# One PSUM bank written beside every item of the order, shared bank pairs, and down tiles in two banks

**Profiler page.** The page is one execution under the profiler, slowest core; times in us unless marked ns, Lnnn a source line. Parts: engine busy times, 40 slices in busy tenths (PEclk is TensorE's granted clock), DMA queues, the critical chain, the costliest instruction groups (busy, mean ns, idle before and its releaser), DMA issues.

```text
span 925.8 us, 16132 instructions
## 1 busy us (share of the span) xinstructions
PE 904.9 (98%) x6259; PEld 400.1 (43%) x6259; DVE 634.0 (68%) x1044; ACT 473.2 (51%) x640; POOL 297.3 (32%) x510
## 2 busy tenths in 40 slices
PE   7999999999999999999999999999999999999998
PEld 5556445544544454323445322234532222345445
DVE  7995346768879877888977887788777771352221
ACT  3562342133257332787332598873359999741340
POOL 4767362233136430132513011143301101433240
PEclk9999999999999999999999999999999999999999
DMA  8000060051000050000015000000000000000000
GB/s 281 1 1 1 1 114 1 1 100 17 1 2 1 1 107 9 1 1 2 1 46 69 25 1 2 2 1 1 1 24 2 1 1 2 1 1 1 24 1 23
DMA packets 19819, 20.24 MB, mean 22 GB/s; under 512 B 3104, under 2 KB 18464, under 8 KB 19744
## 3 DMA queue, kind: packets, MB, share of 16 engines
q1 hardware_dynamic: 18096, 17.77, 8.7%
q10 hardware_dynamic: 1648, 1.44, 0.5%
HBM read 12.78 MB, written 6.29 MB: 21 GB/s over the span
## 4 chain that ended last, share of the span: by engine, by line
PE 90%; DVE 5%; ACT 2%; issue 2%; POOL 1%; DMA 0%; ACTq 0%; DVEq 0%; POOLq 0%
PE ps L1253 13%; PE ps L1044 13%; PE ps L1073 12%; PE ps L1046 12%; PE ps L1045 12%; PE ps L1206 8%; PE ps L1234 7%; PE ps L1074 6%; ACT inter L655 2%; PE ps L1031 1%; PE ps L1177 1%; DVE sg L976 1%; DVE sg L979 1%; PE ps L1218 1%; PE ps L1157 1%
## 5 line engine op out<-in xcount | busy, mean ns | idle before, releaser
L655 ACT ACTIVATE inter<-ps 128x1024 f32<-128x1024 f32 (+3 forms) x320 | 267.2, 896 | 122.0 <-PE ps L1234 120.3
L979 DVE TENSOR_REDUCE sg<-ps 128x2 f32<-128x1024 f32 (+3 forms) x211 | 210.4, 1029 | 35.0 <-PE ps L1206 20.4
L529 POOL TENSOR_TENSOR inter<-wreg,inter 128x512 f16<-128x512 f32 x112 | 130.1, 1168 | 210.8 <-ACT inter L634 210.6
L671 ACT ACTIVATE wreg<-ps,gelu_in 128x512 f32<-128x512 f32 x100 | 68.7, 687 | 226.6 <-PE ps L1046 226.6
L539 POOL TENSOR_SCALAR_AFFINE_SELECT inter<-inter 128x128 f32<-128x128 f32 x256 | 67.6, 295 | 329.7 <-ACT inter L655 329.5
L1073 PE MATMUL ps<-wd,inter 128*128 128x512 f16 x512 | 169.9, 380 | 0.0
L976 DVE TENSOR_REDUCE sg<-ps 128x1 f32<-128x512 f32 (+3 forms) x218 | 128.4, 634 | 33.9 <-PE ps L1206 22.7
L1253 PE MATMUL ps<-inter,v 128*17 128x512 f32 (+3 forms) x1280 | 145.2, 533 | 0.2 <-DVE sg L979 0.2
L1074 PE MATMUL ps<-wd,inter 128*128 128x256 f16 x512 | 139.6, 273 | 0.0
L842 DVE SCALAR_TENSOR_TENSOR wreg<-ps,kappa,wreg 128x512 f32<-128x512 f32 x116 | 86.5, 746 | 71.0 <-PE ps L1046 67.7
L1234 PE MATMUL ps<-qreg,kreg 50*128 50x512 f16 (+3 forms) x640 | 104.1, 350 | 5.0 <-ACT inter L655 2.8
(11 more groups left out here) (137 smaller groups left out, 893.2 us busy)
## 6 DMA issues: line engine op xcount, KB each, us to landing
qk_split<-oT SPq DMA_DIRECT2D x4, 1024.0 KB, 4.1
kreg<-qk_split SPq DMA_DIRECT2D x24, 128.0 KB, 4.4
qreg<-qk_split SPq DMA_DIRECT2D x24, 128.0 KB, 7.2
xres<-in_L_attn_x SPq DMA_DIRECT2D x3, 512.0 KB, 8.8
out_x<-xres SPq DMA_DIRECT2D x3, 512.0 KB, 3.0
kreg<-in_L_ffn_gate_W_packed SPq DMA_DIRECT2D x4, 256.0 KB, 5.8
kreg<-in_L_ffn_up_W_packed ACTq DMA_DIRECT2D x4, 256.0 KB, 7.2
kreg<-in_L_ffn_down_W_packed SPq DMA_DIRECT2D x1, 1024.0 KB, 9.9
```

The lines of the kernel that those rows point to most:

```text
L529: pool.tensor_tensor(inter[:, 1, u, :], prod_ring[:, u % 3, :], inter[:, 0, u, :], ALU.subtract).then_inc(s_inter, 1)
L655: act.activation(p_slot(pair)[:, :, 0:w // EDGE, :], ps[:, 512 * b:512 * b + 1024].rearrange("p (a k q) -> p a k q", a=2, q=EDGE)[:, :, 0: ...
L979: dve.tensor_reduce(m_part[:, r, part, col:col + 9:8], both[:, :, 0:width], AX.X, ALU.max).then_inc(s_slot_read, 1)
```

**Timings so far.**

| | before |
|---|---|
| median of 3 runs | 927.32 us (926.95 to 927.6) |
| span of the profiled execution | 925.8 us |
| TensorE matmul busy | 904.9 us, 98% |
| VectorE busy | 634.0 us, 68% |
| ScalarE busy | 473.2 us, 51% |
| GpSimd busy | 297.3 us, 32% |
| granted TensorE clock | full speed in every slice |

**Reference program.**

```python
def ffn(x):
    Wg, Wu, Wd = dequant(gate), dequant(up), dequant(down)
    gate = x @ Wg.T
    up = x @ Wu.T
    gelu = tanh(0.7978845608028654 * (gate + 0.044715 * gate ** 3)) * gate * 0.5 + gate * 0.5
    return (gelu * up) @ Wd.T

def attention(x):
    q, k, v = split(x @ w_project.T)               # 16 heads of 16
    att = softmax(where(causal, -1e9, q @ k.T / 4))
    return (att @ v) @ w_out.T

x = x + 0.5 * ffn(layernorm(x))
x = x + attention(layernorm(x))
x = x + 0.5 * ffn(layernorm(x))
```

**Patch.** Each letter that writes PSUM outside the feed-forward items and the weighted values now has a digit behind it, its first bank: an item that needs a pair (s, m, t, q, v) takes that bank and the next. Waits before a write are worked out from who emptied that bank last. The four down tiles use banks 0 and 1 in turn, so 2 and 3 can hold guests while down tiles run. The two banks of a maximum are always read by one joined reduction. The strings are all new. Counted from them, items s are 4, 28, 4, 60, 5, 91, 4, 124 before and 5, 27, 7, 57, 7, 89, 8, 120 after, for the stretches from the second to the ninth of the strings (feed-forward and attention in turn); items m are 24, 51, 17, 38, 44, 41, 56, 28, 53 before and 26, 50, 20, 39, 41, 39, 57, 33, 47 after, for the first nine.

```diff
+        PV_BANK, DOWN_BANKS = 4, 2
...
-        EARLY, EDGE = 5, P // 2
+        EDGE = P // 2
-        pair_bank = []
-        for b in range(2 * len(steps)):
-            k = b - max(f for f in first_pairs if f <= b)
-            pair_bank.append(0 if k < EARLY else 2 * ((k - EARLY + 1) % 2))
...
+        COUPLED = ("scores", "max", "transpose", "qk", "v")
...
-            ("smpssmesmspsmpssmpmspsmspsmsmspsmspsmspmspsmspsmpsmspsmssssmmspsppsmmspsmspsmspsmspsmpsmspsm"
...
+            ("s0ppm6s2s0ps6s2ps0m6ps2s6m0ps2s0e5s6m2s0ps6m2s0pm6s2s0ps6m2pm0s6s2pm0s6ps2s6s0ps2s6m0s2pm6s0"
...
-                    if kind in SLOTTED and stretch == "ffn":
-                        at, turn = ((4, 5), (6, 7))[turn], 1 - turn
+                    if kind in COUPLED:
+                        at = (first_bank, first_bank + 1)
                     elif kind in SLOTTED:
-                        at = tuple(5 + (ring + a) % 3 for a in range(2 if kind == "max" else 1))
-                        ring += len(at)
+                        at = (first_bank,)
+                    elif kind in ("gate", "up"):
+                        at = (u % 2 + 2 * (kind == "up"),)
+                    elif kind == "down":
+                        at = (u[0] % DOWN_BANKS,)
+                    elif kind == "pv":
+                        at = (PV_BANK,)
...
-        def down_bank(n):
-            return bank(n)
+        def down_bank(cc, n):
+            return bank(n % DOWN_BANKS if cc else n)
...
-                    if in_two(kind, at):
-                        for a in range(2):
-                            dve.tensor_reduce(m_part[:, r, part, col + 8 * a:col + 8 * a + 1], bank(at[a], width),
-                                              AX.X, ALU.max).then_inc(s_slot_read, 1)
-                    else:
-                        dve.tensor_reduce(m_part[:, r, part, col:col + 9:8], both[:, :, 0:width],
-                                          AX.X, ALU.max).then_inc(s_slot_read, 1)
-                    read[0] = sum(2 if in_two(x[0], x[3]) else 1 for x in slots[:slot[0] + 1])
+                    dve.tensor_reduce(m_part[:, r, part, col:col + 9:8], both[:, :, 0:width],
+                                      AX.X, ALU.max).then_inc(s_slot_read, 1)
+                    read[0] = slot[0] + 1
...
+            def banks_free(counts):
+
+                if "slot" in counts:
+                    pe.wait_ge(s_slot_read, counts["slot"])
+                if "probs" in counts:
+                    pe.wait_ge(s_p, counts["probs"])
...
```

More of the change, by code:

```diff
@@ L198, in macaron_block @@
         NGRP = NG * NCH
-        EARLY, EDGE = 5, P // 2
+        EDGE = P // 2
         first_pairs = [2 * first_step[NG * c] for c in range(NCH)]
-        pair_bank = []
-        for b in range(2 * len(steps)):
-            k = b - max(f for f in first_pairs if f <= b)
-            pair_bank.append(0 if k < EARLY else 2 * ((k - EARLY + 1) % 2))
-        same_bank = [max([k for k in range(b) if pair_bank[k] == pair_bank[b]], default=-1) for b in range(2 * len(steps))]
         causal = []
@@ L226, in macaron_block @@
         PLAN = (
[L227 to L240, removed]
@@ L241, in macaron_block @@
-            ("smpssmesmspsmpssmpmspsmspsmsmspsmspsmspmspsmspsmpsmspsmssssmmspsppsmmspsmspsmspsmspsmpsmspsm"
-             "msmspsmspmspmsspmssmpssmpsmsmspsmspssmsppmsspsmspmssesmspsmpsmspsmsmspsmspsmsmspsmspsmspsspm"
-             "msspsspsspsppssesspspsspsspspssespssesspspssesspspsspspsspssppp"),
-            "fcfffccffcffffcfffcfccfffccfccnfffffffftffffffffffffffff",
+            ("fnfffffffffffft4fffffq4fq6ffffnfv4ffffffffm4m6fm2m4m6fm2m4m6fmft2fm5fm6m2m4fm2m4m6fm2m4fmfff"
+             "m5fffm2m4m6fm2m4m6"),
@@ new lines, in macaron_block @@
+            ("fnffffm4m6fmt4ffq6q4ffm7ffm4m6fm4m6fm4m6fnfffm4m6ffmv4m7ffm4m6ffm4m6fm4m6ffm4m6fm4m6ffm4m6ff"
+             "m4fm2m6m4ft2fmffm5s2s6m4fm2m4m6fm2m4m6ffm2m4m6ffm2s4m6fm2s4s6fm4m6m2fmffm5"),
+            ("s2s6ps2m0m6pe5m0s2m6pps0s6m2e5s0m2s6pm0m6s2ps0m2s6e5s0m6s2e5s0m6s2ppm0m6s2e5s2s0pm6s2s0pm2s6"
+             "ppm0ms2s6e5s2s0s6pm5m2s0m6ppp"),
+            ("fffc5fm6m4fm6m4fnc7fffc5c4fm6m4fc7c6fc5t6c4ffc5c4q6fq4c7c6nffffm4m6ffm4m6ffm4m6ffm4m6mfv4m7f"
+             "m2m4m6ft2fm4m6ffm2s4m6fm2m4s6fm2m6ffm2m4m6fs2m4fm6m2s4fm6m4s2fm2m6ffs2m4m6fs2"),
@@ new lines, in macaron_block @@
+            ("pm6s2s0ps6s2pmm5m0s6ps2s6s0ps2s6m0ps2m6s0pm2s6s0m2m6ps2s6m0e5m2s0s6pm0s2pm6s0pm2s0m6pm2s0s6p"
+             "s0s6s2m0s6pm2s0pps6m2s0e5m6s2m0pm6s2ps0s2m6e5s0m6s2pm0s6s2pm6s0s2ps0m2s6s0pmppm5m2s6s0e5s6s2"
+             "m0e5m6s0s2pm0s6ps2m0m6ps0m6s2pm0s6s2pm6m2s0e5m0s6pppm2"),
+            ("m6fc5fc4ffm6m4ffm6m4ffm6m4nffm6m4fffm6m4ffc5c4fc5c4c7fc5c4m6mfc5fc4t6m5fc4fnfm4m6ffffm4m6ff"
+             "m2m4m6fm2m4m6ft2q4q6ffm2s4m6fm2s4m6ffs2m4m6ffs2m4m6fs2s4m6fm2m6m4ffs2m6m4fmv6"),
+            ("m5s0ps2m6s0pm2s6ps0m2s6ps0m2s6ps0m2s6pm0s2m6pm0s2m6s0ps2s6s0ps2m6s0s2pm6s0pps2m6s0pm2s6ps0m2"
+             "s6pm0s2m6s0m2s6ps0m2s6pm0s2ps6m0s2ps6m0ps2m6s0e5s2m6s0ps2m6s0ps2s0m6s2pps0s6e5s2m0s6pm2s0s6p"
+             "s2m0ps6m2s0e5s6m2s0pm6s2ps0m6ms2ps0s6pm5m2s0ps6m0s2pm6s2s0pm2s0s6ps0m2s6e5s0m2s6e5m0s2m6ps0"
+             "s6m2pm0s2m6pm0s2ps6m2s0pm6m2s0ps6s0m2pm6s2ps0m6s2e5s0m6s2pm0s2s6ps2m0m6s2ppp"),
@@ new lines, in macaron_block @@
+            ("fffc5ffm4m6ffm4m6ffc5ffm4m6fffc5fc4fm6m4ffc7c5c4c6fc5fm6m4mffc5c4fc5m7ffm4m6ffm4m6m2ffm4m6f"
+             "m2m4m6ffm2s4m6ffs2m4s6fm2m4s6fm2m6m4ffnm2m6s4fffs2s4m6ft2s6"),
+            ("s0ppm6s2s0ps6s2ps0m6ps2s6m0ps2s0e5s6m2s0ps6m2s0pm6s2s0ps6m2pm0s6s2pm0s6ps2s6s0ps2s6m0s2pm6s0"
+             "s2pmps6s0m5m2ps6m2s0ps6m2s0ps6m2s0ps6m2s0ps6m2s0pm6s2s0m6ps6m2s0ps6m2s0ps6m2s0ps6m2s0ps6m2s0"
+             "ps6m2s0ps6m0s2m6m2s0ps6m0s2ppm6s0s2e5m0s6s2pm6s0ps2m6s0pm2s6m0s2m6pm0s2s6ps0m2ps6m0s2ps6m0s2"
+             "ps6m0s2ps6m0s2ps6m0s2mps6s0s2m5ps6ps0s2s6ps0s2s6pps0e5s2s6ps0ps2s6ps0s2e5s6ps0s2ps6s0e5s2s6p"
+             "s0s2pps6s0s2pps6s0ps2s6e5s0s2ps6s0ps2ppp"),
@@ L245, in macaron_block @@
+            "fc5c4fffffc5ffffc5c4fffc5fc5c4fc5c4fffffc5ffffc5fffffffffffffnffft2ff",
             "ffffffffffffffffffffffffffffffffffffffffffffffff",
@@ L277, in the_order @@
             for (stretch, k), plan in zip(MAIN, PLAN):
-                turn, ring = 0, 0
                 if stretch == "ffn":
@@ L283, in the_order @@
                         order.append(("resume", k, None, None))
-                for letter in plan:
+                for i, letter in enumerate(plan):
+                    if letter.isdigit():
+                        continue
                     kind, n, u = next(queues[letter])
+                    first_bank = int(plan[i + 1]) if plan[i + 1:i + 2].isdigit() else None
                     at = None
-                    if kind in SLOTTED and stretch == "ffn":
-                        at, turn = ((4, 5), (6, 7))[turn], 1 - turn
+                    if kind in COUPLED:
+                        at = (first_bank, first_bank + 1)
                     elif kind in SLOTTED:
-                        at = tuple(5 + (ring + a) % 3 for a in range(2 if kind == "max" else 1))
-                        ring += len(at)
+                        at = (first_bank,)
[5 more added lines that the diff above has]
+                        at = (PV_BANK,)
                     order.append((kind, n, u, at))
@@ L299, in macaron_block @@
         written = {(kind, n): k + 1 for k, (kind, n, _, _) in enumerate(slots) if kind != "max"}
[L302 to L312, removed]
+        place = written
         def products_of(n, u):
@@ L319, in macaron_block @@
                      for n in HOSTED}
-        before, seen = [], {"pairs": 0, "groups": 0, "downs": TPC, "slots": 0, "low": 0, "projected": 0}
+        before, seen = [], {"pairs": 0, "groups": 0, "downs": TPC, "slots": 0, "projected": 0}
+        free_at = []
+        emptied = {m: ("residual", 2 + m) for m in range(TPC)}
         for kind, n, u, at in order:
             before.append(dict(seen))
+            if kind in ("gate", "up", "down", "scores", "pv") or kind in SLOTTED:
+                counts = {}
+                for b in at:
+                    if b in emptied:
+                        by, count = emptied[b]
+                        counts[by] = max(counts.get(by, 0), count)
+                free_at.append(counts)
+            else:
+                free_at.append(None)
             if kind == "scores":
                 seen["pairs"] += 1
+                emptied[at[0]] = emptied[at[1]] = ("probs", seen["pairs"])
+            elif kind == "gate":
+                emptied[at[0]] = ("gelu", n * NT + u + 2)
+            elif kind == "up":
+                emptied[at[0]] = ("product", n * NT + u + 2)
             elif kind == "pv" and u:
                 seen["groups"] += 1
+                emptied[PV_BANK] = ("o", seen["groups"])
             elif kind == "down" and u[1] == 3:
                 seen["downs"] += 1
+                emptied[at[0]] = ("residual", 1 + seen["downs"])
```

(87 more changed lines are left out.)

**Effect.** New time over old: 1.0075, so slower.

The kernel after took 934.36 us (median of 4 runs, 933.88 to 934.92) against 927.38 us before: a ratio of 1.0075, with a 95% interval of 1.0061 to 1.0089. It is 7.0 us slower.

The account below looks back on a forecast made before the run. The prediction took ScalarE to bound the attention stretches and TensorE the feed-forward stretches. It summed 927.3 - 6 - 1 - 2 to about 918 to 919 us and predicted 919 us, between 907 and 931.

Parts of the forecast that it names:

- ScalarE is what fills first in attention: Attention stretches: ScalarE was taken as the limit, busy 65 of 75 us against 25 of 75 in the preceding feed-forward stretch.
- ten score pairs moved out: Attention to feed-forward stretches: about 10 us off ScalarE, less about 2 us TensorE and 1.5 us maxima, leaving about 6 us.
- the net price of the prediction: Per moved score pair: 1.03 us of ScalarE time saved in attention, 0.22 us of TensorE time paid in feed-forward.
- Joined reads give 1 us: VectorE's reads of 109 maxima: one joined read saves 0.05 to 0.14 us over two single reads, counted as 1 us.
- A better order gives 2 us: Scores may take any of three pairs, with a fitted order: wins back 2 us of ScalarE's idle tenth.
- The two down banks cost little: Feed-forward down tiles on two banks: little cost, since a down tile takes far longer than its residual; no size given.
- The way to a slower kernel: Attention: scores wait for 1.22 us reductions in three shared pairs, giving back 15 us, about 934 us; chance of slower 0.20.
- The count of 165 maxima: Attention, in the slower case: 0.05 us lost at each of 165 maxima and at some of the 293 score pairs.

**Why the prediction was wrong.**

The prediction was 919 us, faster; the kernel took 934.4 us, slower. The main cause is the order of two DMA issues on SyncE. The new string has the letter v last in the feed-forward stretch ahead of the third attention stretch. That letter also starts, in SyncE's program, the trip of the last chunk's queries and keys to DRAM and back. So SyncE first came to the output store of chunk 0, waited for the last residual, and sent queries and keys off at 514.0 us, though they were ready at 492.7 us. TensorE stood still for 16.6 us. With the store put behind that trip and nothing else changed, the kernel took 914.8 us, 19.6 us less (it is called the corrected kernel below); with the trip put behind the store in the kernel before, that went from 927.0 to 945.7 us, with a wait of 16.1 us.

Point by point:

- **ScalarE is what fills first in attention; ten score pairs moved out give about 6 us net, at 1.03 us a pair.** The direction held; the size is shown for six pairs only. With the ten pairs put back into the corrected kernel, it took 926.5 us, 11.7 us more, and 925.6 us with other banks for the last four, 10.8 us more. Six of the pairs were worth 4.3 us in the trace, 0.7 us each, close to the net price of the prediction (1.03 - 0.22 us). The four ahead of the last attention stretch cost 7.3 us, or 5.8 us with the other banks, because in that order TensorE ran out of work at the start: in the second of these it is busy 4.46 us of 8 there instead of 7.90. The kernel before, with four early pairs but other items between the first score pairs, is busy 8.00 us of 8 at that place, so part of this price is that order's and not the pairs'. How large a part was not run.
- **Joined reads give 1 us.** The price of one was right and its effect too small. The prediction had two single reads end 1.27 us after the first starts; in the trace of a kernel with single reads in attention they end 1.28 us after it, against 1.22 us for a joined read. Undoing the joined reads in the attention stretches cost about 3 us (918.0 against 914.8 us), of 9.2 us more busy time of VectorE for 152 maxima.
- **A better order gives 2 us.** Not shown. The two items above, measured one at a time, add to more than the corrected kernel's gain of 12.3 us over before, but one of them is overstated, and what the two are worth together was not run. TensorE's waits for exponentials and for reads of maxima fell from 6.0 us before to 1.4 us in both the kernel after and the corrected one, which order, banks and joined reads made together.
- **The two down banks cost little.** Nothing in the trace of the kernel after speaks against it: no wait of TensorE for a residual is among the listed ones.
- **The way to a slower kernel: scores and maxima share three pairs, and TensorE waits for reductions.** The loss came, and by chance at almost the named time (934 us), but not by this way. All of the sharing was in the kernel of 914.8 us, and in the kernel after TensorE's waits for a maximum's reduction come to 1.0 us in all. The count of 165 maxima in that sentence was also wrong: the letter m also stands for the two items that close each group of maxima, so 165 letters are fewer maxima.

The step that failed is the one never taken: the prediction summed what the strings do on TensorE, ScalarE and VectorE, and left out SyncE, whose program is made from the same list. Its terms summed to -9 us; measured with SyncE's order mended, -12.3 us. The missing term is +19.6 us. It consists of the wait and its tail. From the score pair ahead of the wait to the product that waited, TensorE took 16.95 us instead of 0.23 us in the corrected kernel, 16.7 us more. The items behind it, two maxima's products, two score pairs and twice eight matmuls of weighted values, took 5.62 us at a granted clock of 0.50 instead of 3.04 us at 1.00, 2.6 us more. Together that is 19.3 us.

The Trainium skill, "DMA: Bandwidth & Descriptors", in the section "Anatomy of one DMA — SWDGE (gpsimd) path", says that DMA engines do not wait on semaphores and that any such wait happens on the issuing sequencer before dispatch. This trace agrees: the store, whose data came at 513.5 us, held the issues behind it on SyncE, and the next left at 514.0 us.

**What to carry to other kernels.**

When one list of items drives several engines, a moved letter moves the work of all of them. For each letter that starts a DMA, read from the trace when its data is ready, which issue stands ahead of it on the same queue and what that one waits for; here a store that no engine waits for stood ahead of the moves that TensorE needs next, and swapping them was worth 19.6 us. If a change of order loses time, look at the longest single wait first: one hole of 16.6 us hid a gain of 12.3 us.

**What the runs showed of the hardware.**

- After the wait of 16.6 us the granted clock stayed at 0.50 (1.2 GHz) for 5.6 us of full work, which took 2.6 us longer than the same items at 1.00; the mean over the wait itself was 0.56. The Trainium skill, "TensorE: Matmul & The Clock Gate", Part 1, has the gate set the clock by how busy TensorE has been recently; this trace agrees.
- The clock also fell without one long wait. With four score pairs alone at the head of the last attention stretch, TensorE was busy 1.10 of 4 us with no single wait over 1.5 us; the granted clock was 1.00 in the first half of these, 0.81 in the second, 0.50 in the 2 us behind them and 0.89 in the next 3 us. Over the 15 us behind them the mean was 0.91, and TensorE was recorded busy for 14.97 us. So the busy record doesn't show this loss; the clock column does.
- The trip of queries and keys to DRAM and back in 13 DMAs (one of 1 MB out, twelve of 128 KB in) took 18.9 us from its first issue to TensorE's restart. Of these 5.28 us were the way out, up to its landing, about 6 us were SyncE's issuing of the twelve, and 7.50 us were from the last issue to landing.
- One VectorE reduction over two PSUM banks (128 x 1024 f32) took 1.22 us; of two reductions of one bank each, the second started 0.60 us after the first, and the pair ended after 1.28 us.
